# Cross-attention of a decoder layer: P V for two rows of keys at every eighth slot, and the denominators in one slot

## The diff under test

P V is issued for two rows of keys together, at slots 1, 9, 17 and 25 of a period and once at the very end. Both parts of the denominators are issued in slot 6. ScalarE copies the finished context of the period before after the exponential of slot 3, where it was slot 2.

```diff
     if i:
-        put(("den", i - 1), 6, 7)
+        put(("den", i - 1), 6, 6)
...
                     exps(i, s)
-                    if s == 2 and i:
+                    if s == 3 and i:
                         take_context(i - 1)
...
-                    if s % HPG == 1:
-                        if s > HPG:
-                            values(i, s // HPG - 1)
-                        elif i:
-                            values(i - 1, KVT - 1)
+                    if s % (2 * HPG) == 1:
+                        for n in range(2):
+                            if s > HPG:
+                                values(i, s // HPG - 2 + n)
+                            elif i:
+                                values(i - 1, KVT - 2 + n)
                     for job, piece in PERIOD[i][s]:
                         work(job, piece)
-            values(GROUPS - 1, KVT - 1)
+            for n in range(2):
+                values(GROUPS - 1, KVT - 2 + n)
```

## The computation

```python
Q = (query @ Wq).reshape(b, q_len, G, Hpg, dh) / math.sqrt(dh)
K = (key @ Wk).reshape(b, kv_len, G, dh)
V = (value @ Wv).reshape(b, kv_len, G, dh)
scores = jnp.einsum('bqghd,bkgd->bghqk', Q, K)
scores = scores + m * rel[None, None, None]          # a slope per head
scores = jnp.where(mask[:, None, None, None, :], scores, neg)
w = jax.nn.softmax(scores, axis=-1)
out = jnp.einsum('bghqk,bkgd->bqghd', w, V)
out = out.reshape(b, q_len, G * Hpg * dh) @ Wo
```

## Baseline

| what | value |
|---|---|
| median of three runs | 1417.66 us |
| lowest and highest | 1413.38 and 1418.14 us |
| the profiled execution's own time | 1418.76 us |
| its span in the profile | 1417.0 us |
| mean granted TensorE clock | 0.939 |
| busy: TensorE | 1207.2 us (85%) |
| busy: VectorE | 858.4 us (61%) |
| busy: ScalarE | 624.1 us (44%) |
| busy: GpSimd | 695.3 us (49%) |

### Its profile

The page is one execution under the profiler, slowest core; times in us unless marked ns, Lnnn a source line. Parts: engine busy times, 40 slices in busy tenths (PEclk is TensorE's granted clock), DMA queues, the critical chain, the costliest instruction groups (busy, mean ns, idle before and its releaser), DMA issues. The chain is left out here.

```text
span 1417.0 us, 15096 instructions
## 1 busy us (share of the span) xinstructions
PE 1207.2 (85%) x5410; PEld 598.2 (42%) x5410; DVE 858.4 (61%) x1070; ACT 624.1 (44%) x1050; POOL 695.3 (49%) x383
## 2 busy tenths in 40 slices
PE   5988897757889999999999999998546888888875
PEld 2433343324534454444444454442213554554553
DVE  0768587862756556765566656661127767776762
ACT  0243233221355555465545545465023556555544
POOL 1010011100368688776667887778305556555652
PEclk8999898977899999999999999999668999999997
DMA  9465153404120113011030111000050000000000
GB/s 327 133 271 171 67 193 98 153 22 120 36 92 24 46 35 94 18 28 38 21 93 23 46 35 34 5 20 1 0 182 0 9 16 8 16 16 15 8 15 23
DMA packets 43736, 90.53 MB, mean 64 GB/s; under 512 B 6328, under 2 KB 22588, under 8 KB 43088
## 3 DMA queue, kind: packets, MB, share of 16 engines
q1 hardware_dynamic: 33904, 53.88, 13.0%
q0 software_dynamic: 6048, 32.25, 6.2%
q10 hardware_dynamic: 3712, 3.48, 0.7%
HBM read 59.15 MB, written 12.47 MB: 51 GB/s over the span
## 5 line engine op out<-in xcount | busy, mean ns | idle before, releaser
L936 DVE TENSOR_REDUCE c_mx<-c_ps_mx 128x1 f32<-128x1024 f32 x256 | 305.3, 1213 | 175.9 <-PE c_ps_mx L857 174.3
L762 ACT ACTIVATE c_probs<-c_ps_s 128x512 f32<-128x512 f32 x512 | 294.8, 599 | 258.4 <-PE c_ps_s L868 241.2
L711 POOL TENSOR_TENSOR c_acc<-c_acc,c_probs 128x1024 f32<-128x1024 f32 x160 | 375.2, 2383 | 9.6 <-ACT c_probs L762 9.0
L868 PE MATMUL c_ps_s<-c_q,c_k 128*128 128x512 f32 x512 | 272.3, 553 | 26.9 <-ACT c_probs L762 17.7
L278 PE MATMUL a_ps_qkv<-a_w_qkv,a_xT 128*128 128x512 f32 x384 | 177.7, 624 | 16.1 <-DMA a_xT<-in_xT_t 8.1
L868 PEld LDWEIGHTS c_ps_s<-c_q,c_k 128*128 128x128 f32 x512 | 94.2, 190 | 201.7 <-ACT c_probs L762 136.2
L857 PE MATMUL c_ps_mx<-c_k,c_q 101*128 101x512 f32 x512 | 168.2, 410 | 11.0 <-DMA c_q<-c_q_lo 9.4
L711 POOL TENSOR_TENSOR c_acc<-c_probs 128x1024 f32<-128x1024 f32 x32 | 75.4, 2379 | 203.1 <-PE c_ps_job L835 144.7
L881 PE MATMUL c_ps_pv<-c_probs,c_v 128*32 128x512 f32 x1024 | 138.4, 613 | 1.8 <-ACT c_probs L762 1.8
L278 PEld LDWEIGHTS a_ps_qkv<-a_w_qkv,a_xT 128*128 128x128 f32 x384 | 76.8, 202 | 113.1 <-issue 95.3
L857 PEld LDWEIGHTS c_ps_mx<-c_k,c_q 101*128 101x128 f32 x512 | 96.6, 194 | 49.6 <-issue 17.8
(11 more groups left out here) (155 smaller groups left out, 1734.8 us busy)
## 6 DMA issues: line engine op xcount, KB each, us to landing
a_w_raw<-in_w_ffn POOLq DMA_DIRECT2D x32, 768.0 KB, 6.2
ctxT<-in_ctxT SPq DMA_DIRECT2D x4, 2048.0 KB, 9.4
c_q<-c_q_hi SPq DMA_DIRECT2D x128, 64.0 KB
w_quantized<-a_w_ints POOLq DMA_DIRECT2D x18, 384.0 KB, 2.8
c_k<-c_k_hi SPq DMA_DIRECT2D x32, 128.0 KB
c_q<-c_q_lo SPq DMA_DIRECT2D x64, 64.0 KB
out<-f_res SPq DMA_DIRECT2D x16, 256.0 KB, 2.0
a_w_qkv<-in_w_qkv SPq DMA_DIRECT2D x3, 1024.0 KB, 11.6
```

The lines of the kernel that those rows point to most:

```text
L711: nc.gpsimd.tensor_tensor(to, old, pair_tile(n), ALU.add).then_inc(summed, 1)
L762: nc.scalar.activation(exp_tile(n), ps_s[n % 2][:], ACT.Exp).then_inc(exp_done, 1)
L868: nc.tensor.matmul(ps_s[n % 2][:], k[:, g, kt * P:(kt + 1) * P], q[:, g, j, :], start=True, stop=True).then_inc(s_done, 1)
L936: nc.vector.tensor_reduce(out=mx[:, i % 2, m:m + 1], in_=ps_mx[m % 2][:], axis=AX.X, op=ALU.max).then_inc(mx_taken, 1)
```

## Timing with the edit

Slower: a run takes 1.9% more time than it did.

With the change the kernel takes 1442.92 us (median of 4 runs, 1439.09 to 1447.49) beside 1416.36 us without it (4 runs): ratio 1.0193, 95% interval 1.0174 to 1.0211, some 26 us slower. All of it lies in cross-attention: from the first score matmul of the stage to the last the span is 623 us before (371.1 to 994.1) and 648 us after (372.1 to 1020.1).

What follows compares the result with a forecast made beforehand. TensorE was taken to set cross-attention's pace. Removing 79 change-overs at 0.28 us gave at most 22 us; half kept, 11 us, gave 1406 us, with 1393 to 1418 us in 8 of 10 cases.

Steps and rivals of the forecast that it cites:

- the sum: Cross-attention: 79 fewer change-overs between P V or denominator blocks and scores, 0.28 us each, at most 22 us; half kept, 11 us.
- TensorE's share over a long window: Cross-attention, 570 to 910 us: TensorE busy 332.14 of 340 us at clock 1.00, so shortening its sequence shortens the stage.
- The price of a change-over: Going into and out of a column-sharing block of four matmuls costs TensorE about 0.19 + 0.09 = 0.28 us per block.
- The waits on VectorE and ScalarE: Between joined blocks TensorE waits for VectorE's 1212 ns maxima, and scores wait for ScalarE; half of 22 us is lost.
- slot 8, two slots behind the denominators: Evicting the denominators behind slot 6's exponential holds ScalarE, so a score two slots on waits; no separate size given.
- GpSimd's earlier start: In cross-attention GpSimd starts its next sums a slot earlier, which costs nothing.
- The way to the other side: Cross-attention: new waits take all gain, clock falls 1.00 to 0.97, some 10 us lost, 1428 us; chance of slower 0.10.

## Afterwards

### Why the prediction was wrong

The prediction was 1406 us, faster by 11 us; the kernel took 1442.9 us and became 26 us slower, ratio 1.0193 (1.0174 to 1.0211).

**The main cause** is one of the moved blocks. A period of the stage has 32 slots with one score matmul each, and P V of one row of 128 keys is a block of four matmuls. The block of key row 6 stood at slot 29, in a stretch that holds scores and little else, where TensorE waits for ScalarE's exponentials anyway. There it cost 0.30 us: by so much slots 29 to 31 became shorter when it was left out of the kernel before. The change moved it to slot 1 of the next period, where it costs 0.92 us. And with the block gone TensorE has so little to do at the period's end that its granted clock falls: in one such place it does single score matmuls with waits of 0.26, 0.64 and 0.16 us between them, and the next 3.3 us run at a clock of 0.56, close to 1.2 GHz instead of 2.4, with a pair of maxima taking 1.05 us instead of 0.62 us. So it went at 11 of 14 period starts, and at none in the kernel before. With this block alone put back, the changed kernel took 1415.15 us (ratio to before 0.9991, 0.998 to 1.0002): the whole loss is gone. With the clock kept up by five useless matmuls in each of 15 periods it took 1422.5 us, so some 20 of the 26 us are the clock's and the rest the block's; by the slots' lengths it is 16 us (14 periods of 5.21 - 4.04 us in slots 0 and 1) and 11 us. The Trainium skill ("TensorE: Matmul & The Clock Gate", section "A second HAM failure mode: psum-queue depth-cycling") tells of a kernel in which short, frequent idling of TensorE between groups of matmuls made the clock swing between its two levels; this trace, at 1.00 and then 0.56, agrees.

**The step that failed** is the sum: it priced all 79 joins alike, as a gain of 0.28 us each, and kept half. At the join of key rows 6 and 7 there was a loss in its place: a period's start and end became 0.92 - 0.16 = 0.76 us longer at full clock, and 1.17 us more by the clock. The prediction looked at TensorE's share over a long window (332 of 340 us busy, clock 1.00) and took every block for one that TensorE is waited for. The 7.9 us in which it was not busy were not spread out; 6.8 us of them lie at the ends of eight periods (0.25 and 0.55 us at one of them), around the very block that the change took away.

**The price of a change-over**, foretold as 0.28 us, was right at one join and too high over all. Slot 13, which lost a block, became 2.27 - 1.16 = 1.11 us shorter and slot 17, which gained a second, 2.87 - 2.02 = 0.85 us longer, 0.26 us apart; the two parts of the denominators gave back 3.79 - 3.56 = 0.23 us. But from slot 21 to 25 it was 1.01 - 0.86 = 0.15 us, and from slot 5 to 9 a loss, 0.82 - 0.95 = -0.13 us. The Trainium skill ("TensorEngine Tiling (Array Packing)", section "Key Properties") states that a change of tiling mode drains TensorE; that three of these four joins save time agrees with it, and what the saved time consists of was not measured.

**The waits on VectorE and ScalarE**, which were to take half of the gain, were right in kind and took all of it. Slots 14 to 16 became 0.49 us longer a period, and waits for VectorE's maxima rose from 0.2 to 2.6 us between 423 and 979 us; slot 8, two slots behind the denominators, became 0.13 us longer as foretold, though its cause was not singled out. In slots 0 to 24 TensorE idles 0.87 us a period instead of 0.17 us, and slots 2 to 28 are together as long as before, to 0.01 us. From these two, an estimate: the four joins there gave some 0.7 us a period, under 0.2 us each, and the waits took it back. That GpSimd's earlier start costs nothing held: it is among none of the waits of TensorE's matmuls in that window.

**The way to the other side** was named: waits between the joined blocks that let the clock fall to 0.97, for 1428 us and 10 us lost. The clock did fall, to 0.97 between 423 and 979 us and 0.96 between 570 and 910 us. But those waits did not lower it: with those blocks joined and the last one apart it stayed at 1.00. And the 10 us were worked out on 340 us of a stage of 623 us; the clock cost 16 to 20 us. The prediction left out the block that had cost little where it was.

**Left open:** the block moved alone, with all others single, costs 17 us and lets the clock fall at 6 of the 14 period starts, not 11. The other joined blocks, harmless with this one in its old place, make it fall more often together with the move; TensorE then idles 1.35 us at a period's end for 1.20 us, but that this is the reason was not tried.

### What to carry to other kernels

Before work is moved, see what its engine waits for at the place it leaves: work that runs while its engine would wait for another costs little there (0.30 us here) and more where its engine sets the pace (0.92 us). A mean share of 98% busy over some eight periods hides such a place; the timeline of one period, or the start-to-start length of each slot, shows it. And where TensorE must wait in short pieces, some work belongs into the waits: emptying them can cost more in the clock behind them than the work itself. With the block left out, slots 29 to 31 gave 0.30 us and the next two slots lost 0.96 us.

### What the runs showed of the hardware

Two of these runs turn the usual sign. Leaving out one P V block in eight made the kernel 8 us slower (1424.2 us for 1416.0 us), and adding 75 matmuls whose results nobody uses made another one 20 us faster (1422.5 us for 1442.9 us). In both the work itself cost little (0.30 us a block; the useless matmuls left slots 29 to 31 at 2.61 us for 2.62 us) and the granted clock of TensorE decided: 0.97 from 423 to 979 us without the work, 0.99 and 1.00 with it. No wait of a matmul that the profile shows in the changed kernel's window was longer than 0.9 us.
